# Gate/up products of the experts as whole float32 matmuls, in place of three float32r products of high and low parts

## Chip, cores and metric

The kernel runs on all 8 NeuronCores of one Trainium2 chip. Each core runs the same program on its own 128 rows of the output; every core has all 1024 rows of the input, so nothing is exchanged between cores. The metric is the time of one execution in microseconds on the device, that of the slowest core.

## What is computed

One block of a transformer: attention and then a mixture of experts, both behind a layer norm whose scale and shift come from a small vector c. All is float32.

```python
x = L0_attn_x                                   # (1, 1024, 256)
sa, ca, ga, sb, cb, gb = split(silu(c) @ wmod, 6)   # ga, gb: magnitude kept at 0.25 or more
h = layernorm(x) * (1 + ca) + sa
x = x + ga * attention(h)                       # 16 heads of 16, 4 groups of keys and values
h = layernorm(x) * (1 + cb) + sb
# experts: E = 8, hidden 256, inner 256, top 2
logits = h @ router_weight.T + router_bias
scores = softmax of the two largest logits, 0 elsewhere
gate_up = einsum('th,ehj->etj', h, gate_up_proj) + gate_up_proj_bias
gate, up = gate_up[..., ::2], gate_up[..., 1::2]
gate = minimum(gate, 7.0); up = clip(up, -7.0, 7.0)
act = (up + 1.0) * gate * sigmoid(1.702 * gate)
expert_out = einsum('eti,eih->eth', act, down_proj) + down_proj_bias
x = x + gb * einsum('te,eth->th', scores, expert_out)
```

All eight experts are computed for all 128 rows of a core; the scores weigh them. The change concerns the product h x gate_up_proj and what prepares it.

## The kernel before

The program gives every engine its own list of instructions, written out by hand; semaphores order them. There is no planner: what stands earlier in an engine's list runs earlier.

**Stages.** First come loads, the modulation vector, the layer norm of all 1024 rows, and the keys, values and queries. Then attention, one group of four heads after another: PE computes full-width scores for the row maxima (`half_scores`, L933), DVE takes each maximum (`half_max`, L678) and joins them (`split_shift`, L710 to L715), PE transposes the result into the queries (`shift_rows`, L952), ACT copies it (L479), PE computes scores again with keys on the partitions (`unit_scores`, L965), ACT takes exponentials (L488), and PE multiplies by the values (`values`, L981). The table BETWEEN fixes which of these steps PE puts between the units of scores. At the end of each group PE transposes the sums (`head_rows`, L989), and DVE divides by them (`normalise_heads`, L687 and L689). PE then transposes again (`attention_rows`, L994), DVE copies (`attention_columns`, L695), and the output projection follows (`project_out`, L1007). A short serial part gives x1, its layer norm (DVE L577 to L588, POOL L327), h2T, which is the modulated input of the experts, transposed (ACT L530, DVE L757), and the router's logits (PE L1090).

**Expert stage.** PE runs `gate_up(e)` for experts 0 to 5 in a row. Then for each expert e it runs `activation_rows(e)` (two transposes, L1120), `gate_up(e + 6)` as long as there is one, and `down(e - 1)` (L1129, two float32 matmuls of 256 columns that add to one PSUM bank). ACT takes the tanh (L540) and the scaled up part (L545) of each expert and copies the transposed activations (L552). DVE forms the gated products (L806, L814, L818). Biases of experts 0 to 4 are added into the banks ahead (L1072).

**Gate/up before.** The kernel splits both operands into a high part, rounded to float32r, and a low part, the rest. The product is then three matmuls for each of the two halves of the hidden dimension: high x high (L1104), high x low of the weights (L1105), and low of h2 x high (L1109). That makes six matmuls of 128x128 by 128x512 for an expert.

The high parts of the weights are made in 16 pieces of 128x512 (8 experts x 2 halves): pieces 0 to 7 by ACT (L502) at the places that HIGH_AT names between the exponentials, pieces 8 to 15 by DVE (L700): 8 and 9 after the last maxima, 10 to 12 after normalise_heads(1), and 13 to 15 after normalise_heads(2) and the first attention_columns. POOL subtracts to get the low parts (L369), four pieces early and twelve after its work on the gates. The same for h2: ACT L533, DVE L760, and DVE L763 for the low part. The low parts lie in a small buffer of their own and, from the fourth expert on, in the buffers of queries and keys that are no longer read.

**Loads.** SP issues all transfers in one queue (L267 to L308). Gate/up weights come in four transfers of 1 MB, two experts each. The first goes to gu_first; the three others go to the memory `early` that normalised x, hT and the key parts have left, so each waits until that is free. Then the down weights follow in two transfers of 1 MB: experts 0 to 3 into w_mod_b after its last reader (gates_full), experts 4 to 7 into gu_first after POOL's fourth subtraction (gu_lo). The output's transfer is last in this queue.

Of the kernel before, what the change touches and what calls it, by code (L numbers as in the profile page):

```python
# [8 lines left out]
F32 = mybir.dt.float32  # L9
# [7 lines left out]
P = 128  # L17
# [40 lines left out]
CAP = 2 * LIMIT / (1 + math.exp(-ALPHA * LIMIT))  # L58
GU_LOW_FIRST = 3


GU_HIGH_FIRST = 4
GU_HIGH_ACT = 8
HIGH_AT = {(0, 0, 0): (1,), (0, 0, 4): (2,), (0, 0, 7): (3,), (0, 1, 1): (4,), (0, 1, 4): (5,),
           (0, 1, 5): (6,), (1, 1, 0): (7,)}
EXPERT_BUFS = 4

HIGH_AT_DVE = ((8, 9), (10, 11, 12), (13, 14, 15))
GU_AHEAD = 6
# [7 lines left out]
def adaln_block(nc, first, x, wmod_a, wmod_b, wqkv, rows, wout, rwt, bgu, bdown, wgu, wdown, out):  # L77

    with ExitStack() as ctx:
# [33 lines left out]

        gu_high = sb("gu_high", [P, EXPERTS, C, 2 * INNER], F32R)
        gu_low_own = sb("gu_low_own", [P, GU_LOW_FIRST, C, 2 * INNER], F32R)

        down_raw = [w_mod_b[:, :, :].rearrange("p c (e n) -> p (c e) n", e=2), gu_first[:, :].rearrange("p (e n) -> p e n", e=4)]

# [63 lines left out]
        k_op = keys[:, :].rearrange("p (s t) -> p s t", s=SLOTS)  # L182
        h2_high, h2_low = (keys[:, i * D:(i + 1) * D].rearrange("p (c t) -> p c t", c=C) for i in range(2))
        size = C * 2 * INNER
        later = [queries[:, i * size:(i + 1) * size] for i in range(EXPERTS - GU_LOW_FIRST - 1)] + [keys[:, T:T + size]]
        gu_low = [gu_low_own[:, e, :, :] for e in range(GU_LOW_FIRST)] + [m.rearrange("p (c n) -> p c n", c=C) for m in later]

# [43 lines left out]
        bgu_step, bgu_ready = map(sem, ("bgu_step", "bgu_ready"))  # L231
        gu_hi, gu_hi_dve, gu_lo, h2_hi_act, h2_hi_dve, h2_lo = map(sem, ("gu_hi", "gu_hi_dve", "gu_lo", "h2_hi_act", "h2_hi_dve", "h2_lo"))
        gu_full, tanh_ready, up_scaled, glu_ready, up_ready, act_ready, aT_full, aT_ready = map(
# [30 lines left out]
        @block.sync  # L264
        def _(sp):
            def x_pair(tp):
                sp.dma_start(x_sb[:, 2 * tp:2 * tp + 2, :], x[:, 2 * tp:2 * tp + 2, :]).then_inc(x_in[tp], 16)  # L267

            sp.dma_start(first_sb[:, :], first).then_inc(first_in, 16)
            x_pair(0)  # L270
            x_pair(1)
            sp.dma_start(w_mod_a[:, :, :], wmod_a).then_inc(mod_a_in, 16)
            x_pair(2)
            x_pair(3)
            sp.dma_start(w_qkv[:, :, :], wqkv).then_inc(wqkv_in, 16)
            sp.dma_start(rows_all[:, :], rows.partition_broadcast(P)).then_inc(rows_in, 16)

            sp.wait_ge(bgu_zero, 1)
            sp.dma_start(b_gu_raw[0:EXPERTS, :], bgu).then_inc(bgu_in, 16)
            sp.dma_start(b_gu_raw[LOW_ROW:LOW_ROW + EXPERTS, :], bgu).then_inc(bgu_in, 16)  # L280
            sp.dma_start(rw_t[:, :, :], rwt).then_inc(rwt_in, 16)
            sp.dma_start(b_down[:, :], bdown).then_inc(bdown_in, 16)
            sp.dma_start(w_mod_b[:, :, :], wmod_b).then_inc(mod_b_in, 16)
            sp.dma_start(w_out[:, :, :], wout).then_inc(wout_in, 16)
            for i in range(EXPERTS // 2):
                if i == 1:

                    sp.wait_ge(xT_full, HALVES)
                if i == 2:

                    sp.wait_ge(q_full, 1)
                    sp.wait_ge(kv_full, HALVES)
                if i == 3:

                    sp.wait_ge(kx_full, SLOTS * HALVES)
                sp.dma_start(w_gu[i], wgu[:, 2 * i:2 * i + 2, :, :]).then_inc(gu_in[i], 16)
            n = EXPERTS // 2
            for i in range(2):
                if i == 0:

                    sp.wait_ge(gates_full, 2 * C)
                else:

                    sp.wait_ge(gu_lo, 2 * C)
                sp.dma_start(down_raw[i], wdown[:, i * n:(i + 1) * n, :]).then_inc(down_in[i], 16)

            sp.wait_ge(out_ready, 1)
            sp.dma_start(out, out_sb[:, :]).then_inc(stored, 16)  # L308
            sp.wait_ge(stored, 16)

        @block.gpsimd
        def _(pool):
# [40 lines left out]

            def gu_low_part(i):

                e, c = divmod(i, C)
                if i < GU_HIGH_ACT:
                    pool.wait_ge(gu_hi, i + 1)
                else:
                    pool.wait_ge(gu_hi_dve, i - GU_HIGH_ACT + 1)  # L360

                g = i - GU_LOW_FIRST * C
                if 0 <= g < G:
                    pool.wait_ge(max_full, HALVES * HPG * (g + 1))
                if G <= g < 2 * G:
                    pool.wait_ge(score_full, score_step(g - G + 1, 0, 0 if g - G else 1))
                if g == 2 * G:
                    pool.wait_ge(score_full, score_step(G, 0, 0))
                nc.gpsimd.tensor_tensor(gu_low[e][:, c, :], w_gu[e // 2][:, e % 2, c, :], gu_high[:, e, c, :].bitcast(F32),  # L369
                                        ALU.subtract).then_inc(gu_lo, 1)  # L370

            for i in range(GU_HIGH_FIRST):
                gu_low_part(i)


            pool.wait_ge(gates_evac, 1)
# [17 lines left out]
            nc.gpsimd.tensor_tensor(x_biased[:, :], x_sb[:, 0, :], out_bias[:, :], ALU.add).then_inc(x_biased_ready, 1)  # L394

            for i in range(GU_HIGH_FIRST, EXPERTS * C):
                gu_low_part(i)

# [3 lines left out]
        def _(act):  # L402
# [94 lines left out]

            def gu_high_part(i):

                e, c = divmod(i, C)  # L500
                act.wait_ge(gu_in[e // 2], 16)
                nc.scalar.copy(gu_high[:, e, c, :], w_gu[e // 2][:, e % 2, c, :]).then_inc(gu_hi, 1)  # L502

            shifted_queries(0, 0)
            gu_high_part(0)
            for (u, part), unit in BETWEEN.items():
                for kt in range(KT):
                    exponentials(u, kt, part)
                    if (u, part, kt) == (0, 1, 1):
                        act.wait_ge(gates_full, 2 * C)  # L510
                        nc.scalar.copy(gates_raw[:, :, :], ps[:, 6, :].rearrange("p (b d) -> p b d", b=2)).then_inc(gates_evac, 1)
                    for i in HIGH_AT.get((u, part, kt), ()):
                        gu_high_part(i)
                    if u and kt == 3:
                        attention_out(u - 1)
                    for what, *which in unit[kt]:
                        if what == "shift":
# [13 lines left out]
                                 bias=shift_b[:, 0:1]).then_inc(h2_act, 1)  # L531
            act.wait_ge(h2_act, 1)
            nc.scalar.copy(h2_high[:, 0, :], h2T[:, 0, :]).then_inc(h2_hi_act, 1)  # L533

# [39 lines left out]
        def _(dve):  # L574
# [121 lines left out]

            def gu_high_part(i):
                e, c = divmod(i, C)
                dve.wait_ge(gu_in[e // 2], 16)
                nc.vector.tensor_copy(gu_high[:, e, c, :], w_gu[e // 2][:, e % 2, c, :]).then_inc(gu_hi_dve, 1)  # L700

            def split_shift(step, u, part):
# [16 lines left out]
            for n in range(H):  # L719
# [11 lines left out]
                if n == 3 * HPG + 1:  # L731
                    normalise_heads(0)
            for i in HIGH_AT_DVE[0]:
                gu_high_part(i)
            dve.wait_ge(gates_ready, 1)
            nc.vector.reciprocal(inverse_gate[:, :], gates[:, 1, :]).then_inc(inverse_ready, 1)
            for u in range(1, G - 1):
                normalise_heads(u)
                if u == G - 2:
                    attention_columns(0)  # L740
                for i in HIGH_AT_DVE[u]:
                    gu_high_part(i)
            normalise_heads(3)
# [14 lines left out]
                                    ALU.add).then_inc(h2_dve, 1)  # L758
            dve.wait_ge(h2_dve, 1)
            nc.vector.tensor_copy(h2_high[:, 1, :], h2T[:, 1, :]).then_inc(h2_hi_dve, 1)  # L760
            dve.wait_ge(h2_hi_act, 1)
            dve.wait_ge(h2_hi_dve, 1)
            nc.vector.tensor_tensor(h2_low[:, :, :], h2T[:, :, :], h2_high[:, :, :].bitcast(F32), ALU.subtract).then_inc(h2_lo, 1)  # L763

# [68 lines left out]
        def _(pe):  # L833
# [260 lines left out]
            def gate_up(e):  # L1094
# [3 lines left out]

                pe.wait_ge(gu_lo, (e + 1) * C)
                if e == 0:  # L1100
                    pe.wait_ge(h2_hi_act, 1)
                    pe.wait_ge(h2_hi_dve, 1)
                for c in range(C):
                    nc.tensor.matmul(ps[:, bank, :], h2_high[:, c, :], gu_high[:, e, c, :], start=False, stop=False)  # L1104
                    nc.tensor.matmul(ps[:, bank, :], h2_high[:, c, :], gu_low[e][:, c, :], start=False, stop=False)  # L1105
                if e == 0:
                    pe.wait_ge(h2_lo, 1)
                for c in range(C):
                    last = nc.tensor.matmul(ps[:, bank, :], h2_low[:, c, :], gu_high[:, e, c, :], start=False, stop=(c == C - 1))  # L1109
                last.then_inc(gu_full, 1)  # L1110
# [92 lines left out]
```

## Time and profile before

| | us |
|---|---|
| time, median of 3 runs (91.97 to 92.02) | 92.00 |
| time of the profiled execution | 92.22 |
| its span, first to last instruction, slowest core | 89.7 |
| spans of the 8 cores | 88.6 to 89.7 |
| PE busy | 82.5 |
| DVE busy | 60.5 |
| ACT busy | 48.5 |
| POOL busy | 42.8 |

The profile is one execution, taken on the slowest core. PE is TensorE (PEld its loads of the stationary operand, which overlap the matmuls), DVE VectorE, ACT ScalarE, POOL GpSimd, SP SyncE. L12 is line 12 of the kernel. A float32 matmul appears as two records, a float32r matmul as one. Matmuls are pipelined, so the duration of a single record is longer than the distance to the next one; the chain of work gives each piece only the time that it adds. The engines' busy times overlap; what counts is the chain that ends last.

### The profile page before, as it was taken

The numbers are of one execution on the slowest core, as the hardware profiler recorded it, in microseconds if no ns is written. First come the engines' busy times: TensorE is split into PE (matmuls) and PEld (weight loads), VectorE is DVE, ScalarE is ACT, GpSimd is POOL, SyncE is SP. The second block draws the span as 40 slices with busy tenths as digits, with TensorE's granted clock in tenths as the row PEclk, the third lists the DMA queues.
The fourth block names the chain that finished last, engine by engine and source line by source line (L and its number), as shares of the span: only waits on it lengthen the run. The fifth ranks groups of instructions, "written<-read, shape, count | busy, mean of one in ns | idle before, by whom it ended". The sixth has DMA issues, their size and how long they took to land.

```text
span 89.7 us, 1932 instructions; the slowest of 8 cores (88.6 to 89.7 us)
## 1 busy us (share of the span) xinstructions
PE 82.5 (92%) x677; PEld 67.6 (75%) x677; DVE 60.5 (67%) x166; ACT 48.5 (54%) x114; POOL 42.8 (48%) x46
## 2 busy tenths in 40 slices
PE   5999997998979999999999999969999999999980
PEld 5999996977858987777676648747787776788850
DVE  0523877398898599969988997784584992347210
ACT  5000159495686599988659988611235514437310
POOL 7920526000099948999999889897200000000000
DMA  1899999999999400698000000000000000000001
GB/s 45 68 199 364 277 203 283 353 290 362 332 296 321 157 18 0 230 354 336 22 0 0 0 7 0 0 4 7 0 0 0 0 0 0 0 4 0 0 0 58
DMA packets 2649, 10.30 MB, mean 115 GB/s; under 512 B 440, under 2 KB 704, under 8 KB 1744
## 3 DMA queue, kind: packets, MB, share of 16 engines
q1 hardware_dynamic: 2640, 10.18, 37.7%
q8 instruction: 5, 0.08, 0.4%
q14 instruction: 4, 0.03, 0.1%
HBM read 10.05 MB, written 0.13 MB: 114 GB/s over the span
## 4 chain that ended last, share of the span: by engine, by line
PE 58%; DMA 12%; DVE 10%; ACT 9%; SPq 5%; issue 2%; ACTq 0%
DMA rows_all<-in_rows 12%; PE ps L965 8%; PE ps L1129 8%; PE ps L981 7%; PE ps L933 5%; PE ps L1104 4%; PE ps L1109 4%; PE ps L1105 4%; DVE neg_half L678 4%; SPq L267 4%; DVE gu_high L700 3%; ACT probs L488 3%; PE ps L882 2%; PE ps L1120 2%; PE ps L1072 2%
## 5 line engine op out<-in xcount | busy, mean ns | idle before, releaser
L678 DVE TENSOR_REDUCE neg_half<-ps 128x1 f32<-128x512 f32 x32 | 20.4, 684 | 2.6 <-PE ps L933 2.5
L488 ACT ACTIVATE probs<-ps 128x512 f32<-128x512 f32 (+1 forms) x40 | 18.7, 526 | 3.7 <-PE ps L965 3.1
L965 PE MATMUL ps<-queries,keys 128*128 128x512 f32 (+1 forms) x40 | 13.9, 410 | 0.4 <-ACT probs L488 0.4
L843 PE MATMUL ps<-warm 128*128 128x128 f32 x82 | 12.9, 322 | 1.0 <-DVE warm L613 1.0
L843 PEld LDWEIGHTS ps<-warm 128*128 128x128 f32 x82 | 12.4, 237 | 1.1 <-DVE warm L613 1.0
L933 PE MATMUL ps<-keys,queries 128*128 128x512 f32 x32 | 11.5, 422 | 0.4 <-ACT queries L448 0.4
L369 POOL TENSOR_TENSOR queries<-early,gu_high 128x512 fp32r<-128x512 f32 x8 | 10.8, 1376 | 1.1 <-DVE gu_high L700 1.1
L965 PEld LDWEIGHTS ps<-queries,keys 128*128 128x128 f32 x40 | 7.3, 189 | 3.7 <-ACT probs L488 2.0
L981 PE MATMUL ps<-probs,v_op 128*32 128x128 f32 x256 | 8.4, 275 | 0.0
L981 PEld LDWEIGHTS ps<-probs,v_op 128*32 128x32 f32 x256 | 6.6, 109 | 1.6 <-issue 1.1
L700 DVE CAST gu_high<-early 128x512 fp32r<-128x512 f32 x8 | 7.4, 970 | 0.0
L552 ACT COPY probs<-ps 128x256 f32<-128x256 f32 x8 | 3.0, 372 | 8.0 <-PE ps L1120 7.9
L327 POOL TENSOR_TENSOR rstd<-var_eps,minus_half 128x2 f32<-128x2 f32 (+1 forms) x5 | 3.7, 735 | 7.6 <-DVE var_eps L584 7.6
L806 DVE SCALAR_TENSOR_TENSOR probs<-probs,ps 128x256 f32<-128x256 f32 x8 | 3.3, 417 | 5.5 <-ACT probs L545 5.5
L933 PEld LDWEIGHTS ps<-keys,queries 128*128 128x128 f32 x32 | 5.8, 188 | 1.4 <-DVE keys L671 0.6
L412 ACT ACTIVATE early<-x_sb,minus_mean,rstd 128x256 f32<-128x256 f32 x4 | 2.3, 603 | 8.1 <-DVE minus_mean L601 8.1
L1104 PE MATMUL ps<-gu_high,keys 128*128 128x512 f32 x16 | 6.5, 405 | 0.0
L369 POOL TENSOR_TENSOR gu_low_own<-gu_first,gu_high 128x512 fp32r<-128x512 f32 x4 | 5.1, 1282 | 1.6 <-ACT gu_high L502 1.5
L337 POOL TENSOR_SCALAR b_gu_raw<-b_gu_raw 40x256 f32<-40x256 f32 x1 | 0.9, 855 | 9.2 <-PE ps L933 9.2
L577 DVE BATCH_NORM_STATS2 stats<-x_sb 128x6 f32<-128x256 f32 x8 | 3.0, 415 | 3.3 <-DMA x_sb<-in_x 3.3
L1109 PE MATMUL ps<-gu_high,keys 128*128 128x512 f32 x16 | 5.0, 396 | 0.0
L882 PE MATMUL ps<-w_qkv,early 128*128 128x128 f32 x32 | 4.1, 281 | 0.7 <-DMA w_qkv<-in_wqkv 0.6
(144 smaller groups left out, 166.5 us busy)
## 6 DMA issues: line engine op xcount, KB each, us to landing
early<-in_wgu SPq DMA_DIRECT2D x3, 1024.0 KB, 9.4
x_sb<-in_x SPq DMA_DIRECT2D x4, 256.0 KB, 7.8
w_mod_b<-in_wmod_b SPq DMA_DIRECT2D x1, 1024.0 KB, 11.7
gu_first<-in_wgu SPq DMA_DIRECT2D x1, 1024.0 KB, 14.6
w_mod_b<-in_wdown SPq DMA_DIRECT2D x1, 1024.0 KB, 6.2
gu_first<-in_wdown SPq DMA_DIRECT2D x1, 1024.0 KB, 7.9
w_mod_a<-in_wmod_a SPq DMA_DIRECT2D x1, 512.0 KB, 8.1
w_qkv<-in_wqkv SPq DMA_DIRECT2D x1, 384.0 KB, 9.8
```

The lines of the kernel that those rows point to most:

```text
L369: nc.gpsimd.tensor_tensor(gu_low[e][:, c, :], w_gu[e // 2][:, e % 2, c, :], gu_high[:, e, c, :].bitcast(F32), ALU.subtract).then_inc(gu_lo, 1)
L488: nc.scalar.activation(probs[:, quad % PROB_BUFS, kt % 4, cols], ps[:, MAX_BANKS + n % SCORE_BANKS, cols], ACT.Exp, scale=1.0 / HD).then_i ...
L678: nc.vector.tensor_reduce(neg_half[:, n, half:half + 1], ps[:, at % MAX_BANKS, :], AXIS_X, ALU.max, negate=True).then_inc(max_done, 1)
L700: nc.vector.tensor_copy(gu_high[:, e, c, :], w_gu[e // 2][:, e % 2, c, :]).then_inc(gu_hi_dve, 1)
L843: nc.tensor.matmul(ps[:, bank, 0:P], warm[:, :], warm[:, :], start=True, stop=True)
L882: last = nc.tensor.matmul(ps[:, 4 + half, at:at + 2 * KV], hT[:, c, t * P:(t + 1) * P], w_qkv[:, c, D:QKV], start=(c == 0), stop=(c == C - 1))
L933: nc.tensor.matmul(ps[:, at % MAX_BANKS, :], q_max[:, g, i, :], k_op[:, g // 2, half * BLK:(half + 1) * BLK], start=True, stop=True).then_ ...
L965: nc.tensor.matmul(ps[:, MAX_BANKS + n % SCORE_BANKS, cols], k_op[:, u // 2, kt * P:(kt + 1) * P], q_exp[:, u, heads, :].rearrange("p i t ...
L981: last = nc.tensor.matmul(ps[i * VW:(i + 1) * VW, 6, 0:P], v_op[:, kt, u, :], probs[:, quad % PROB_BUFS, j, i * P:(i + 1) * P], start=(kt ...
L1104: nc.tensor.matmul(ps[:, bank, :], h2_high[:, c, :], gu_high[:, e, c, :], start=False, stop=False)
L1109: last = nc.tensor.matmul(ps[:, bank, :], h2_low[:, c, :], gu_high[:, e, c, :], start=False, stop=(c == C - 1))
L1129: last = nc.tensor.matmul(ps[:, 0, 0:D], actT[:, e % 2, c, :], w_down(e)[:, c, :], start=False, stop=(e == EXPERTS - 1 and c == IC - 1))
```

## The change

Every expert's gate/up product now multiplies h2T and the weights as they are, in float32: two matmuls an expert in place of six. The copies into high parts (8 on ACT, 8 on DVE), the 16 subtractions on POOL, and the three operations on h2 go, and so do gu_high, gu_low and the semaphores. PE waits for the transfer of the weights instead. The second block of down weights gets a buffer of its own, down_last. Its transfer waits for nothing and stands ahead of the first block's in the queue.

```diff
-GU_LOW_FIRST = 3
-GU_HIGH_FIRST = 4
-GU_HIGH_ACT = 8
-HIGH_AT = {(0, 0, 0): (1,), (0, 0, 4): (2,), (0, 0, 7): (3,), (0, 1, 1): (4,), (0, 1, 4): (5,),
-           (0, 1, 5): (6,), (1, 1, 0): (7,)}
-HIGH_AT_DVE = ((8, 9), (10, 11, 12), (13, 14, 15))
...
-        gu_high = sb("gu_high", [P, EXPERTS, C, 2 * INNER], F32R)
-        gu_low_own = sb("gu_low_own", [P, GU_LOW_FIRST, C, 2 * INNER], F32R)
-        down_raw = [w_mod_b[:, :, :].rearrange("p c (e n) -> p (c e) n", e=2), gu_first[:, :].rearrange("p (e n) -> p e n", e=4)]
+        down_last = sb("down_last", [P, EXPERTS // 2, IC * D])
+        down_raw = [w_mod_b[:, :, :].rearrange("p c (e n) -> p (c e) n", e=2), down_last[:, :, :]]
...
@@ SP
-            for i in range(2):
+            for i in (1, 0):
                 if i == 0:
                     sp.wait_ge(gates_full, 2 * C)
-                else:
-                    sp.wait_ge(gu_lo, 2 * C)
                 sp.dma_start(down_raw[i], wdown[:, i * n:(i + 1) * n, :]).then_inc(down_in[i], 16)
@@ POOL
-            for i in range(GU_HIGH_FIRST):
-                gu_low_part(i)
...
-            for i in range(GU_HIGH_FIRST, EXPERTS * C):
-                gu_low_part(i)
@@ ACT
-            gu_high_part(0)
...
-                    for i in HIGH_AT.get((u, part, kt), ()):
-                        gu_high_part(i)
...
-            act.wait_ge(h2_act, 1)
-            nc.scalar.copy(h2_high[:, 0, :], h2T[:, 0, :]).then_inc(h2_hi_act, 1)
@@ DVE
-            for i in HIGH_AT_DVE[0]:
-                gu_high_part(i)
...
-                for i in HIGH_AT_DVE[u]:
-                    gu_high_part(i)
...
-            dve.wait_ge(h2_dve, 1)
-            nc.vector.tensor_copy(h2_high[:, 1, :], h2T[:, 1, :]).then_inc(h2_hi_dve, 1)
-            dve.wait_ge(h2_hi_act, 1)
-            dve.wait_ge(h2_hi_dve, 1)
-            nc.vector.tensor_tensor(h2_low[:, :, :], h2T[:, :, :], h2_high[:, :, :].bitcast(F32), ALU.subtract).then_inc(h2_lo, 1)
@@ PE, gate_up(e)
-                pe.wait_ge(gu_lo, (e + 1) * C)
-                if e == 0:
-                    pe.wait_ge(h2_hi_act, 1)
-                    pe.wait_ge(h2_hi_dve, 1)
+                pe.wait_ge(gu_in[e // 2], 16)
                 for c in range(C):
-                    nc.tensor.matmul(ps[:, bank, :], h2_high[:, c, :], gu_high[:, e, c, :], start=False, stop=False)
-                    nc.tensor.matmul(ps[:, bank, :], h2_high[:, c, :], gu_low[e][:, c, :], start=False, stop=False)
-                if e == 0:
-                    pe.wait_ge(h2_lo, 1)
-                for c in range(C):
-                    last = nc.tensor.matmul(ps[:, bank, :], h2_low[:, c, :], gu_high[:, e, c, :], start=False, stop=(c == C - 1))
+                    last = nc.tensor.matmul(ps[:, bank, :], h2T[:, c, :], w_gu[e // 2][:, e % 2, c, :], start=False,
+                                            stop=(c == C - 1))
                 last.then_inc(gu_full, 1)
```

## Rows read from the trace of the kernel before

**Rows 1.** The two dies: median span, mean granted TensorE clock.
```profile
die 0 (median of its cores): 89.0 us, clock 1.000
die 1 (median of its cores): 89.2 us, clock 1.000
```

**Rows 2.** Page, part 1: busy us of each engine (share of span) xinstructions.
```profile
PE 82.5 (92%) x677; PEld 67.6 (75%) x677; DVE 60.5 (67%) x166; ACT 48.5 (54%) x114; POOL 42.8 (48%) x46
```

**Rows 3.** Stretches: length, busy PE PEld DVE ACT POOL, clock, DMA share, GB/s.
```profile
27.00:36.80 9.80, 9.51 (x57) 8.16 (x58) 8.24 (x22) 7.86 (x22) 8.10 (x7) 1.00 0.34 116
65.50:87.20 21.70, 21.61 (x103) 17.08 (x102) 11.56 (x40) 9.02 (x26) 0.00 (x0) 1.00 0.00 0
```

**Rows 4.** Chain that ended last, in order: start us, us, engine, line.
```profile
56.05 0.02 issue
...
57.15 2.83 DVE gu_high L700 x3
...
64.99 0.58 PE ps L1090 x4
...
67.07 0.23 PE ps L1104
...
68.01 0.47 PE ps L1109 x2
68.47 0.23 PE ps L1104
...
81.04 0.86 PE ps L1129 x4
81.91 0.22 PE ps L1120 x2
...
85.38 1.74 PE ps L1129 x8
```

**Rows 5.** PE's waits from 22 us, six entries: total us, times, longest.
```profile
PE ps L994 <- DVE attn L689: 0.7, 1, 0.7
...
PE ps L965 <- ACT probs L488: 0.4, 2, 0.2
...
PE ps L1007 <- DVE attnT L695: 0.2, 1, 0.2
```

**Rows 6.** Around 36 us: two chain pieces, DVE, DVE and PE timelines.
```profile
26.95 0.14 issue
...
35.32 0.52 ACT gu_high L502
...
30.87 5.09 DVE L678 TENSOR_REDUCE neg_half<-ps 128x1 f32<-128x512 f32 x8 [0.23 <-PE ps L933]
...
36.25 0.16 DVE L715 TENSOR_REDUCE qx<-max_parts 128x4 f32<-128x8 f32 x1
...
36.68 0.60 PE L952 MATMUL ps<-first_sb,qx 128*128 128x128 f32 x4
```

**Rows 7.** Forms in 64 to 90 us: shapes xcount, busy us, mean ns, idle.
```profile
L1129 PE MATMUL ps<-w_mod_b,probs 128*128 128x256 f32 x16 | 4.1, 379 | 0.0
...
L1129 PEld LDWEIGHTS ps<-w_mod_b,probs 128*128 128x128 f32 x16 | 2.8, 190 | 0.3
```

**Rows 8.** Timelines of PE and ACT; the page's group of DVE's products.
```profile
59.27 0.30 PE L989 MATMUL ps<-first_sb,attn_raw 128*128 128x128 f32 x1
...
64.94 0.30 ACT L533 CAST keys<-attn_raw 128x128 fp32r<-128x128 f32 x1
...
L806 DVE SCALAR_TENSOR_TENSOR probs<-probs,ps 128x256 f32<-128x256 f32 x8 | 3.3, 417 | 5.5 <-ACT probs L545 5.5
```

**Rows 9.** Timelines of POOL and SP (DMA issues); a transfer's time to landing.
```profile
62.81 0.57 POOL L327 TENSOR_TENSOR rstd<-var_eps,minus_half 128x1 f32<-128x1 f32 x1 [0.48 <-DVE var_eps L584]
...
17.86 6.67 SPq L296 DMA_DIRECT2D early<-in_wgu  x3
...
early<-in_wgu SPq DMA_DIRECT2D x3, 1024.0 KB, 9.4
```

More of the change, by code:

```diff
@@ L182, in adaln_block @@
         k_op = keys[:, :].rearrange("p (s t) -> p s t", s=SLOTS)
[L183 to L186, printed above, removed]
         x_biased, out_bias, x1 = (x_sb[:, t, :] for t in (1, 2, 3))
@@ L231, in adaln_block @@
         bgu_step, bgu_ready = map(sem, ("bgu_step", "bgu_ready"))
-        gu_hi, gu_hi_dve, gu_lo, h2_hi_act, h2_hi_dve, h2_lo = map(sem, ("gu_hi", "gu_hi_dve", "gu_lo", "h2_hi_act", "h2_hi_dve", "h2_lo"))
         gu_full, tanh_ready, up_scaled, glu_ready, up_ready, act_ready, aT_full, aT_ready = map(
@@ L352, in _ @@
             pool.wait_ge(pick_ready, 1)
[L354 to L370, printed above, removed]
-            for i in range(GU_HIGH_FIRST):
-                gu_low_part(i)
             pool.wait_ge(gates_evac, 1)
@@ L496, in attention_out @@
                 nc.scalar.copy(attn_raw[:, u % 2, 0:P], ps[:, 6, 0:P]).then_inc(attn_evac, 1)
[L498 to L502, printed above, removed]
             shifted_queries(0, 0)
-            gu_high_part(0)
             for (u, part), unit in BETWEEN.items():
@@ L695, in attention_columns @@
                 nc.vector.tensor_copy(attnT[:, c, :], ps[:, 7, 0:P]).then_inc(misc_free, 1)
[L697 to L700, printed above, removed]
             def split_shift(step, u, part):
```

## The prediction

> **What bounds the kernel now.** I began with the spans and granted clocks of the two dies: medians 89.0 and 89.2 us, both at 1.000 [rows 1], so neither is slowed, and the profiled core (89.7 us) may stand for all. The busy line comes next: PE 82.5 us, DVE 60.5, ACT 48.5, POOL 42.8 [rows 2]. An average hides the stages, so I cut the span. In 65.5 to 87.2 us PE is busy 21.61 of 21.70 us, POOL not at all, ACT 9.02, DVE 11.56 [rows 3]. That is the expert stage, and it is PE's alone.
>
> The chain of work that ended last says the same in order of time: from the first gate/up matmul at 64.99 + 0.58 = 65.57 us to the last down matmul at 85.38 + 1.74 = 87.12 every piece is PE's, without a wait. The second expert's gate/up starts at 67.07 (four pieces of 0.23 us and a pair of 0.47), the third's at 68.47: 1.40 us for six matmuls, 0.233 each. One expert's down product is four records in 0.86 us [rows 4].
>
> In attention, before it, three engines matter. Between 30.87 and 36 us DVE takes eight maxima in a row without a gap (0.64 us each), while ACT alternates exponentials with copies into gu_high [rows 6]. The list of what PE waited for from 22 us on has six entries of 0.7 down to 0.2 us, 2.7 us in all; 0.4 of it is put down to the exponentials [rows 5]. The high/low work of the experts runs on ACT, DVE and POOL in this stage, so what its removal can return is small unless these waits name it.
>
> **The change part by part.** The sum is made against the profiled run: span 89.7, time 92.22, so 2.5 us lie around the span. The median of the three runs is 92.00; I carry the difference over to it.
>
> PE, removed: 8 experts x 6 matmuls of 512 columns in float32r. At 1.40 us an expert that is 11.2 us [rows 4].
>
> PE, added: 8 x 2 matmuls of 512 columns in float32. The trace has no such form. The nearest is the down product: float32 on both sides, 256 columns, two matmuls an expert that appear as four records (16 of these for the first four experts [rows 7]). A record takes 0.86/4 = 0.215 us; the eight of the last two experts take 1.74, 0.2175 each [rows 4]. With twice the columns I take twice that, 0.43 us, and four records an expert: 1.72 us, 13.8 us for eight. Loads of the stationary operand don't show in it: a load record is 190 ns by its mean [rows 7], it fits beside a record of 0.215 us already, and there will be four an expert where there were six. Difference: 1.72 - 1.40 = 0.32 us an expert, 2.6 us in all.
>
> The bounds of this term. Below: a float32 record of 128 columns (the transposes, two in 0.22 us [rows 4]) takes 0.11, one of 256 takes 0.215, a factor of 1.95; with that factor again a record is 0.42 us, an expert 1.68 and the term 2.2. Above: float32r at 512 columns costs 0.233 us, 0.455 ns a column, while the float32 record, if it is two passes over 256 columns, runs at 0.215/512 = 0.42 ns. If float32 at full width has the slower pace, a record is 0.466 us, an expert 1.86, the term 3.7. I keep the middle, doubled from float32's own row, which is nearest in format and differs in width alone.
>
> The Trainium skill balances old and new differently. By "TensorE: Matmul & The Clock Gate" (Back-to-back issue gap) a warm matmul follows the last one after N/2.4 + 2.5 ns, 216 ns at 512 columns; by "FP8 and Floating Point Precision" (TensorE Precision Notes) a true float32 product makes four passes. An estimate from these pages is 8 x 6 x 0.216 = 10.4 us before and 8 x 2 x 4 x 0.216 = 13.8 after, +3.4 us. The trace measures 0.233 where the page has 0.216, so there the measurement decides.
>
> Does all of the 2.6 us reach the end? PE is the chain throughout the stage, so nothing hides it as long as the others stay ahead, and a slower gate/up only gives them time: before its eight products (0.42 us each) DVE sits idle for 5.5 us already, waiting for ACT, which waits for PE [rows 8]. Behind the last gate/up nothing is changed.
>
> Start of the expert stage: PE loses its waits for the high copies of h2 and for h2_low. But the first gate/up stands behind the router's matmuls (64.99 + 0.58 us [rows 4]), which need h2T itself, and the later of the two copies starts at 64.94 [rows 8], beside them. Worth nothing; if it had still held the first matmul, 0.1 us. PE gains a wait for the weights' transfer, and behind it is queued all of PE's expert work. The last of these three transfers is issued by 17.86 + 6.67 = 24.5 us and lands 9.4 us later by their median [rows 9], some 30 us ahead of its use. Worth nothing; that cover would have to go entirely before it costs.
>
> DVE: three casts into gu_high, 57.15 to 59.98, stand ahead of the last head group's reciprocal [rows 4]. PE's transpose for it runs from 59.27 to 59.57 [rows 8]. After an earlier transpose the chain has 0.02 us until the reciprocal [rows 4]. So without the casts it starts at about 59.6 in place of 59.98: 0.3 to 0.4 us, not 2.83, since the transpose is late next. Everything up to the end hangs on it; I take 0.3. The five other casts lie between 49 and 55.5 us, where no entry of PE's waits names them or what follows them: nothing.
>
> ACT: eight copies of about 0.5 us. Three of them, of which the last is at 35.32 [rows 6], stand in the chain, 1.5 us, which looks like the gain. But PE goes on to the transposes of the second shift, and they need DVE's four small reductions behind the eight maxima; the last ends at 36.25 + 0.16 = 36.41. PE followed an earlier one after 0.14 us, so the transposes can start at 36.55, and they started at 36.68 [rows 6]: 0.1 us, DVE is late next. Bounds: nothing, if their place in PE's queue holds them; 0.5 us, if PE's earlier issue brings the maxima forward too. I take 0.1.
>
> POOL: sixteen subtractions, off the chain; the last ends ahead of the reciprocal deviation of x1, before which POOL sits idle 0.48 us [rows 9]. Nothing.
>
> SP: the second down block no longer waits for gu_lo. It moves to just behind the last gate/up transfer, about 11 us earlier, into a buffer of its own, and runs beside transfers that nobody needs before the expert stage. The first block is now queued behind one more issue and still waits for the gates; it is used only behind six experts' gate/up. POOL issues no transfer. Nothing. Fewer semaphores and instructions may move the 2.5 us around the span by 0.1 or 0.2, either way.
>
> Sum: +2.6 - 0.3 - 0.1 = +2.2 us. Span 91.9, profiled time 94.4, median 94.2.
>
> **The rivals.**
> Float32 streams at the slower pace of float32r. For it: no row explains 0.455 against 0.42 ns a column. Against it: the steady 0.215. 92.0 + 3.7 - 0.4 = 95.3.
>
> Attention returns more. For it: pipelined records hide gaps shorter than themselves. Against it: in 27 to 36.8 us PE is busy 9.51 of 9.80 us [rows 3]. With ACT's upper bound (0.5), as much again up to the last transpose, and 0.3 there, 1.3 us come back in place of 0.4: 93.3.
>
> The other side, not slower: the relieved engines give PE back all its listed waits, 2.7 us [rows 5]: 92.0 + 2.6 - 2.7 = 91.9. It decides once 2.4 us come back. Against it, most of these waits are direct answers (PE transposes, DVE or ACT copies, PE goes on) with no removed work in them.
>
> The clock falls. PE will stream from 65 us to the end for 24 us in place of 21.6. Against it: clock 1.00 through a stage as dense as that, on both dies [rows 1, 3]. Were a tenth of it lost over 24 us, that is 24/9 = 2.7 us more: 96.9. The Trainium skill ("TensorE: Matmul & The Clock Gate", Seeing it yourself) has dense matmuls on three cores of a die lower the clock to 13/16; by that page the estimate would be 24 x 3/13 = 5.5 us more. The trace does not agree: eight dense cores show 1.000.
>
> The change doesn't do what it says: two records for an expert in place of four. 8 x (0.86 - 1.40) = -4.3, so 87.3. The four records of a down product speak against it.
>
> **How the numbers follow.** The forecast, 0.79: 94.2, between 93.5 (term 2.2, return 0.7) and 94.7 (return 0.1 or 0.2, 0.2 around the span). Slower pace 0.09, more return 0.06, lower clock 0.02, not slower 0.03, two records 0.01. The range reaches to the cases on both sides of the forecast, 93.3 to 95.3. A measurement of this kernel can tell about 0.2% (0.18 us) from no change. Faster 0.02, same 0.02, slower 0.96.
>
> **What would show it.** 32 gate/up records 0.43 us apart, 1.72 us an expert; from the first gate/up to the last down 21.55 + 2.6 = 24.2 us; its start near 65.2 in place of 65.57; the last reciprocal right behind its transpose; the second shift's transposes near 36.55. Records 0.466 us apart speak for the slower pace, a start before 64.7 for more return, a granted clock under 1.0 for the fourth rival. I am wrong if PE has new idle time in the expert stage, or if that stage starts later than now.

## The result, and the profile after the change

The changed kernel is slower: both intervals lie above 1. Against 92.01 us, the first comparison gives 94.08 us as median and a ratio of 1.0198 (95% interval 1.0153 to 1.0243). A second one, of six runs beside 17 of the kernel before, gives 93.46 against 92.11 us and 1.0136 (1.0109 to 1.0163). In some runs of both kernels single cores or a die show a lower granted clock and a longer span; the ratios leave out the clearly disturbed ones, and the first median, of four runs, is still lifted by them. Over both comparisons, without the slowest run (99.57 us), nine runs are 93.22 to 94.51 us, with the middle at 93.48. The forecast was 94.2 us, or +2.2; I take +1.4 to +1.8 as measured.

The profiled execution took 93.65 us with a span of 91.8 us, so 1.85 us lie around the span, where there were 2.5. Both dies, for [rows 1]:

```profile
die 0 (median of its cores): 91.7 us, clock 0.999
die 1 (median of its cores): 90.8 us, clock 1.000
```

The busy line, for [rows 2]. POOL lost half of its work, DVE and ACT 7 and 4 us; PE gained 2:

```profile
PE 84.6 (92%) x661; PEld 64.4 (70%) x661; DVE 53.3 (58%) x156; ACT 44.7 (49%) x105; POOL 21.8 (24%) x30
```

The two stretches of [rows 3], the second one as long as the expert stage now is (columns as there). PE is busy 24.23 of 24.30 us:

```profile
27.00:36.80 9.80, 9.43 (x58) 8.28 (x59) 8.26 (x22) 5.87 (x17) 3.23 (x3) 1.00 0.84 249
65.00:89.30 24.30, 24.23 (x88) 14.21 (x87) 11.43 (x39) 8.99 (x26) 0.00 (x0) 1.00 0.00 1
```

The chain of work that ended last, in order of time (start, us, engine and line), for [rows 4]:

```profile
36.34 0.14 issue
36.48 0.63 PE ps L885 x4
...
59.44 0.02 issue
59.46 0.19 DVE rden L634
...
64.56 0.58 PE ps L1023 x4
65.14 6.97 PE ps L1034 x16
...
74.17 1.72 PE ps L1034 x4
...
81.00 0.86 PE ps L1055 x4
...
87.50 1.74 PE ps L1055 x8
```

Four experts' gate/up, 16 records, stand in 6.97 us without a wait; one expert's four records in 1.72. The stage runs from 65.14 to 87.50 + 1.74 = 89.24 us: 24.10 us, where it was 21.55. The forms, for [rows 7] (shapes xcount, busy us, mean ns, idle before): the load of the stationary operand keeps its 190 ns, and now has 0.43 us of matmul beside it. The 24 records here and the 8 of the first two experts are the 32 that were foretold.

```profile
L1034 PE MATMUL ps<-early,attn_raw 128*128 128x512 f32 x24 | 11.1, 592 | 0.0
L1034 PEld LDWEIGHTS ps<-early,attn_raw 128*128 128x128 f32 x24 | 4.5, 190 | 4.5 <-issue 4.4
...
L1034 PE MATMUL ps<-gu_first,attn_raw 128*128 128x512 f32 x8 | 3.7, 603 | 0.0
```

What PE waited for from 22 us on, for [rows 5] (total, times, longest); the wait for DVE's last reduction has come up from 0.6 to 1.0, those for the last division and for the exponentials went down from 0.7 and 0.4:

```profile
PE ps L885 <- DVE qx L657: 1.0, 2, 0.7
...
PE ps L927 <- DVE attn L636: 0.4, 1, 0.4
...
PE ps L898 <- ACT probs L446: 0.2, 1, 0.2
PE ps L940 <- DVE attnT L642: 0.2, 1, 0.2
```

For [rows 6] and [rows 8], PE's timeline and then DVE's. The transposes of the second shift start 0.15 us after DVE's reduction ends (36.17 + 0.16), and the last reciprocal starts 0.04 us behind PE's transpose (59.12 + 0.30):

```profile
36.48 0.63 PE L885 MATMUL ps<-first_sb,qx 128*128 128x128 f32 x4 [0.33 <-DVE qx L657]
...
59.12 0.30 PE L922 MATMUL ps<-first_sb,attn_raw 128*128 128x128 f32 x1
```

```profile
36.17 0.16 DVE L657 TENSOR_REDUCE qx<-max_parts 128x4 f32<-128x8 f32 x1
...
59.46 0.18 DVE L634 RECIPROCAL rden<-ps 128x4 f32<-128x4 f32 x1 [2.37 <-PE ps L922]
```

For [rows 9], SP's transfers; the second down block now goes out at 24.51 us:

```profile
17.85 6.62 SPq L282 DMA_DIRECT2D early<-in_wgu  x3
24.51 0.43 SPq L288 DMA_DIRECT2D down_last<-in_wdown  x1
34.16 0.33 SPq L288 DMA_DIRECT2D w_mod_b<-in_wdown  x1
```

Start times in one trace also hold the core's own luck with the first loads. So for all kernels of this study I read the same four moments on all eight cores, counted from the core's first row maximum on DVE (near 22.5 us), and took the median of the eight. "Start" is the first operation of the router on DVE, which waits for the matmul right ahead of the first gate/up; "stage" is from there to the output's multiplication.

| kernel | second shift's transposes | last reciprocal | start | stage | end of span |
|---|---|---|---|---|---|
| before | 13.58 | 36.82 | 42.52 | 21.54 | 66.63 |
| changed | 13.48 | 36.44 | 42.17 | 24.09 | 68.82 |
| a2_pe_only | 13.60 | 36.82 | 42.53 | 24.09 | 69.18 |
| a3_act_back | 13.61 | 36.55 | 42.27 | 24.09 | 68.93 |
| a4_casts_moved | 13.61 | 36.53 | 42.26 | 21.53 | 66.35 |
| c2_dve_back | 13.50 | 36.46 | 42.18 | 24.09 | 68.84 |
| a6_down_late | 13.48 | 36.46 | 42.18 | 24.09 | 68.84 |
| b1_before_short | 13.51 | 36.74 | 42.38 | 21.52 | 66.47 |
| b3_again | 13.51 | 36.41 | 42.07 | 21.53 | 66.17 |
| a5_high_only | 13.62 | 36.54 | 42.27 | 15.87 | 60.71 |

By this table the change is +2.55 us in the stage, -0.35 ahead of it, +2.2 in the span. The times say less than +2.2: that gap is the one open question behind the prediction, and about half of the experiments are about it.

### The profile page after: what moved, and what is told of

Read it like the earlier page. It is cut to its first block, busy times and chain, and to the rows that moved or that the text cites. A ratio compares the mean times of both kernels' runs of the same rounds, so it can differ in the third digit from the quotient of the medians.

```text
span 91.8 us, 1854 instructions; the slowest of 8 cores (90.3 to 91.8 us)
## 1 busy us (share of the span) xinstructions
PE 84.6 (92%) x661; PEld 64.4 (70%) x661; DVE 53.3 (58%) x156; ACT 44.7 (49%) x105; POOL 21.8 (24%) x30
## 4 chain that ended last, share of the span: by engine, by line
PE 70%; DMA 9%; DVE 9%; ACT 4%; issue 3%; SPq 1%
PE ps L1034 15%; DMA w_mod_a<-in_wmod_a 9%; PE ps L914 9%; PE ps L1055 8%; PE ps L898 8%; DVE neg_half L625 6%; PE ps L866 5%; PE ps L815 4%; PE ps L770 4%; PE ps L885 2%; PE ps L1046 2%; PE ps L1005 2%; PE ps L785 2%; PE ps L940 1%; PE ps L953 1%
## 5 line engine op out<-in xcount | busy, mean ns | idle before, releaser
L1034 PE MATMUL ps<-early,attn_raw 128*128 128x512 f32 x24 | 11.1, 592 | 0.0
L1034 PEld LDWEIGHTS ps<-early,attn_raw 128*128 128x128 f32 x24 | 4.5, 190 | 4.5 <-issue 4.4
L487 ACT ACTIVATE probs<-ps 128x256 f32<-128x256 f32 x8 | 3.1, 387 | 4.0 <-PE ps L1034 4.0
L634 DVE RECIPROCAL rden<-ps 128x4 f32<-128x4 f32 x4 | 0.7, 180 | 7.2 <-PE ps L922 7.2
L815 PEld LDWEIGHTS ps<-w_qkv,early 128*128 128x128 f32 x32 | 3.7, 192 | 0.9 <-issue 0.5
L1055 PE MATMUL ps<-w_mod_b,probs 128*128 128x256 f32 x16 | 4.1, 380 | 0.0
```

The costliest lines, as they stand in the source:

```text
L815: last = nc.tensor.matmul(ps[:, 4 + half, at:at + 2 * KV], hT[:, c, t * P:(t + 1) * P], w_qkv[:, c, D:QKV], start=(c == 0), stop=(c == C - 1))
L1034: last = nc.tensor.matmul(ps[:, bank, :], h2T[:, c, :], w_gu[e // 2][:, e % 2, c, :], start=False, stop=(c == C - 1))
L1055: last = nc.tensor.matmul(ps[:, 0, 0:D], actT[:, e % 2, c, :], w_down(e)[:, c, :], start=False, stop=(e == EXPERTS - 1 and c == IC - 1))
```

## The experiments

### The changed kernel again (a1_after)

> The changed kernel again, for a narrower interval. My theory (the expert stage costs 8 x 0.32 us more on PE, attention gives back 0.4 us): 2.1 to 2.3 us over the kernel before, 1.023 to 1.025 of its time, every core at a granted clock of 1.000. The rival, that the longer dense stage lowers the clock now and then: cores at 0.99 or less in some runs, with spans of 92.5 us or more on those cores alone. A third account, that the stretch around the span became shorter with fewer instructions: time less span near 1.8 us in every run, against 2.5 in the kernel before, and the ratio nearer 1.018.

93.46 us, ratio 1.0136 (1.0109 to 1.0163), not the 1.023 of the theory. Time less the longest span is 1.82 to 1.86 us in every run; in the 17 runs of the kernel before beside it, 2.12 to 2.97. The third account holds, +2.2 us in the span and -0.7 around it. No core of these runs has a granted clock under 0.997, so the rival of a lower clock has nothing to explain here.

### PE's part alone (a2_pe_only)

```diff
-        down_raw = [w_mod_b[...], gu_first[...]]
+        down_last = sb("down_last", [P, EXPERTS // 2, IC * D])
+        down_raw = [w_mod_b[...], down_last[:, :, :]]
...
-                (six float32r matmuls for an expert)
+                pe.wait_ge(gu_in[e // 2], 16)
+                for c in range(C):
+                    last = nc.tensor.matmul(ps[:, bank, :], h2T[:, c, :], w_gu[e // 2][:, e % 2, c, :], start=False, ...)
```

> Only PE's part of the change: two float32 matmuls for each expert, while ACT, DVE and POOL still make all high and low parts, which nobody reads; the second down block has its own buffer but its transfer waits as before. My theory: the expert stage starts at 65.5 to 65.6 us as before (the last reciprocal again waits behind three casts, 0.3 to 0.4 us, and the second shift's transposes come 0.1 us later), then runs 24.1 us; span 0.4 us over that of the changed kernel, 94.3 to 94.6 us. Rival, more comes back from attention than 0.4 us: the stage starts at 66 us or later, time 95 us or more. If the helpers had no weight at all: the stage starts at 65.1 us.

93.79 us, ratio 1.0169 (1.0140 to 1.0198), 0.33 us over the changed kernel. The table shows the same: start 42.53 as before, stage 24.09. The last reciprocal again stands behind the casts (DVE's timeline):

```profile
56.86 2.84 DVE L701 CAST gu_high<-early 128x512 fp32r<-128x512 f32 x3
59.62 0.17 DVE L688 RECIPROCAL rden<-ps 128x4 f32<-128x4 f32 x1
```

So the helpers' work was worth 0.36 us together, not more. The time expected was 94.3 to 94.6, the one measured is lower by the same 0.7 us around the span: 1.75 to 1.82, though all of ACT's, DVE's and POOL's lists are as before. So the short stretch comes with what changed in PE's list.

### ACT's copies put back (a3_act_back)

```diff
+HIGH_AT = {(0, 0, 0): (1,), (0, 0, 4): (2,), ...}
...
+            gu_high_part(0)
...
+                    for i in HIGH_AT.get((u, part, kt), ()):
+                        gu_high_part(i)
```

> The changed kernel with the eight copies of ACT put back at their old places, into a buffer nobody reads; nothing on DVE or POOL. My theory: the second shift's transposes (L885 in the changed kernel) start 0.1 us later, near 36.6 us, and the whole rest moves by that; 0.1 us slower than the changed kernel. Rival, ACT's copies in the chain weigh what the chain gives them (three of 0.5 us): 1 to 1.5 us slower. Rival, their place in PE's queue hides them: 0.0.

93.71 us, ratio 1.0181 (1.0137 to 1.0225), so the times alone can't tell 0.1 us. The table can: transposes 0.13 us later, start and end of the span 0.10 us later. PE's timeline:

```profile
36.70 0.60 PE L897 MATMUL ps<-first_sb,qx 128*128 128x128 f32 x4
```

Three copies that fill 1.5 us of the chain are worth 0.1.

### The last casts moved from DVE to ACT (a4_casts_moved)

```diff
-           (0, 1, 5): (6,), (1, 1, 0): (7,)}
+           (0, 1, 5): (6,), (1, 1, 0): (7,), (1, 1, 7): (13, 14), (2, 1, 3): (15,)}
-HIGH_AT_DVE = ((8, 9), (10, 11, 12), (13, 14, 15))
+HIGH_AT_DVE = ((8, 9), (10, 11, 12), ())
...
```

> The kernel before, with the last three casts (pieces 13 to 15) moved from DVE to places on ACT where it stood idle (before 47 us and near 51 us). PE's six matmuls for each expert stay. My theory: the last reciprocal starts directly behind its transpose, 0.3 to 0.4 us earlier, 91.6 to 91.8 us, faster than both kernels. If the cast's place is worth its whole duration, 2.8 us: 89.2 us. If the casts delay exponentials on ACT that PE waits for: 92.0 us or more, and PE's first waits after 45 us grow by 0.5 us.

Ratio 0.9977 (0.9947 to 1.0007), from nine runs of 91.51 to 92.86 us with the median at 91.79 us: the times alone don't tell it from the kernel before. The profiled span is 0.28 us shorter (table), with the last reciprocal 0.29 us earlier. ACT's timeline, where two casts fit into a place that was idle, and DVE's:

```profile
45.65 1.14 ACT L504 CAST gu_high<-early 128x512 fp32r<-128x512 f32 x2
...
48.75 0.64 ACT L504 CAST gu_high<-early 128x512 fp32r<-128x512 f32 x1
```

```profile
59.49 0.18 DVE L689 RECIPROCAL rden<-ps 128x4 f32<-128x4 f32 x1 [2.37 <-PE ps L991]
```

The place of these three casts was worth 0.3 us of the span, not 2.8.

### DVE's casts put back, without POOL (c2_dve_back)

```diff
...
+            for i in HIGH_AT_DVE[0]:
+                gu_high_part(i)
...
+                for i in HIGH_AT_DVE[u]:
+                    gu_high_part(i)
```

> The changed kernel with the eight casts of DVE back at their old places, without any subtraction on POOL. My theory: alone, a cast takes 0.41 us and not 0.95, so the last three end near 58.3 us, before PE's transpose at 59.1, and the last reciprocal starts at 59.4 to 59.5 as in the changed kernel: cost 0. Then the 0.3 us that the removal gave back came through POOL's subtractions that slowed the casts. Rival, the casts are slow by themselves: 0.95 us each, reciprocal at 59.7 or later, 0.3 us slower.

94.58 and 93.33 us, two runs, too few to tell 0.3 us; the table can. The reciprocal stays where it was (36.46 against 36.44), and the end too. DVE's timeline on core 3, then that line's durations (min, median, max, in ns), here and in the kernel before:

```profile
56.97 1.09 DVE L649 CAST gu_high<-early 128x512 fp32r<-128x512 f32 x3
59.42 0.18 DVE L636 RECIPROCAL rden<-ps 128x4 f32<-128x4 f32 x1 [1.37 <-PE ps L933]
```

```profile
L649 DVE CAST gu_high<-early x8: 416/419/420, 48.9 to 57.6; 128x512 fp32r<-128x512 f32 x8
...
L700 DVE CAST gu_high<-early x8: 413/948/1564, 49.1 to 58.5; 128x512 fp32r<-128x512 f32 x8
```

The same three casts that took 2.83 us in [rows 4] take 1.09 us when POOL doesn't subtract, and end 1.4 us before they could be in the way. So the 0.3 us came back because the subtractions went, not the casts. The Trainium skill ("SBUF — State Buffer", Who interferes with whom) says that a DVE cast in a two-port mode and a GpSimd instruction hold the same pair of ports in turn, each for its whole length. The durations agree, 0.42 us alone against a median of 0.95 beside POOL; no row here shows the ports themselves.

### The down transfers late again (a6_down_late)

```diff
-            for i in (1, 0):
-                if i == 0:
-                    sp.wait_ge(gates_full, 2 * C)
+            for i in (0, 1):
+                sp.wait_ge(gates_full, 2 * C)
```

> The changed kernel with the down transfers in the old order and both behind gates_full, so the block into down_last is issued near 35 us in place of 25. My theory: all transfers are over long before their use either way; no change, 93.4 us. Rival, the early transfer slows others or PE's reads: 0.3 us or more faster than the changed kernel.

93.53 us, ratio 1.0130 (1.0074 to 1.0186); in the table no moment differs by more than 0.02 us. SP's timeline on the profiled core, read here for its order alone:

```profile
37.40 0.33 SPq L286 DMA_DIRECT2D w_mod_b<-in_wdown  x1
37.77 0.43 SPq L286 DMA_DIRECT2D down_last<-in_wdown  x1
```

Sending the second block later, behind the gates, costs and gains nothing.

### PE's list shorter (b1_before_short)

```diff
+        class Once: ...    # wait_ge(semaphore, value) only if PE has not waited for that value before
...
         def _(pe):
+            pe = Once(pe)
```

> The kernel before, with PE's list shorter: a wait is left out where PE has already waited for the same semaphore at that value or a higher one (174 separate wait instructions become 49); order and work are the same. In the first four experiments time less span is 2.3 to 3.0 us where PE has six matmuls for each expert and 1.8 us where it has two, whatever the helpers do, and only the former show a sixth instruction load of 16 KB on queue 8, most often 1 to 2 us after the last instruction. My theory: that sixth load of PE's list holds the end of the program up; here it disappears, time less span is 1.8 us, span as before or up to 0.3 us less, 91.2 to 91.5 us. Rival, the stretch depends on what kind of matmul PE runs at the end: it stays 2.3 to 3.0 us, 92.0 us.

In the built program PE keeps its 447 matmul instructions, and its instructions that only wait fall from 129 to 42; one of them can hold two waits, and the 174 and 49 above are nearer the count of single waits. Ratio 0.9891 (0.9841 to 0.9941), from runs of 91.00, 91.11 and 91.65 us; the three others, 94.62 to 94.68 us with one core each at a granted clock of 0.963, are not in it. The span is 0.16 us shorter in the table (66.63 to 66.47). Time less span is 1.75 to 1.82 us in all six, with PE's six float32r matmuls for each expert. The stretch around the span doesn't hang on the kind of matmul, then, but on something in PE's list that changes with the waits left out. The record of the transfers shows what is missing. From 88 to 93.5 us on core 0 of the kernel before, whose span ends at 89.1 (queue, packets, MB, share; q1 is the output):

```profile
q1 hardware_dynamic: 104, 0.09, 4.9%
q8 instruction: 1, 0.02, 1.5%
```

That packet of queue 8 starts at 91.0 us. The page counts five such loads, as it counts within the span. On the eight cores of that run a sixth one starts at 90.3 to 91.4 us on five, at 86.9 on one, and none is in the record of the other two. The same stretch of core 0 in the shorter list:

```profile
q1 hardware_dynamic: 117, 0.10, 5.6%
```

### PE's list longer, twice (b2_after_long, c1_after_66)

```diff
             for e in range(GU_AHEAD):
                 gate_up(e)
+                if e == 2:
+                    for done in (...36 semaphores...):
+                        pe.wait_ge(done, ...)
...
             down(EXPERTS - 1)
+            for done in (...40 semaphores; 30 in the second kernel...):
+                pe.wait_ge(done, ...)
```

> The changed kernel with 76 waits added to PE's list, all long since met: 36 behind the third expert's gate/up, 40 at the very end, while the output is on its way. My theory of the sixth load: PE's list is as long as before again, the sixth load is back, time less span rises from 1.8 to 2.3 us or more, 94.0 us or more, with the expert stage unchanged at 24.1 us. Rival (kind of matmul): 1.8 us stays, 93.4 us. If the waits themselves take time behind the end of PE's work, the span grows with them, not the stretch around it.

> The changed kernel with 66 met waits in PE's list in place of the 76 of b2_after_long (36 behind the third expert's gate/up, 30 at the very end). With 76 the sixth load came at 88 to 90.5 us, before the output's transfer was over, so nothing waited for it, and the span grew by 0.4 us; with none it never came. My theory: the load is asked for when PE reaches a fixed place in its list, so ten waits fewer put it later, on or behind the last instruction, as in the kernel before; where it comes after the end, time less span is over 2.0 us. Rival, time less span depends on the kind of matmul: 1.8 us on every run whether the load is there or not.

Both missed, with medians of 94.48 and 93.90 us. The sixth load did come back, on all eight cores of both, but not at the end: at 88.3 to 90.5 us with 76 waits, at 87.9 to 89.1 with 66, so not later with fewer. The second kernel, 88 to 92 us on core 0, whose span ends at 91.9:

```profile
q1 hardware_dynamic: 144, 0.13, 10.3%
q8 instruction: 1, 0.02, 1.9%
```

Time less span stayed short, 1.74 to 1.85 and 1.87 to 1.91 us. The ratios are 1.0252 (1.0199 to 1.0305) and 1.0178 (1.0128 to 1.0229), and with 76 waits the span itself is 0.3 us longer, while the stage stays at 24.09 us. A sixth load inside the span costs nothing around it, then. That a load behind the end is what costs 0.7 us fits these numbers, but I didn't manage to bring one back on purpose. Nor is it the length alone. Built, PE's list is 95,552 bytes in the kernel before, 93,440 in the changed one and 89,984 in the short list, but 95,936 and 95,616 with the 76 and 66 waits: these two are at least as long as the list before, and the stretch is short. Shown is that leaving met waits out of the list before takes the 0.7 us away, and that PE's part of the change does too, not through which step.

### Casts moved and list shorter (b3_moved_short, b3_again)

```diff
(both of the above, on the kernel before)
```

> Both together on the kernel before: the last three casts moved to ACT (0.3 us measured in spans) and the shorter list for PE. My theory: the two add, 0.3 + 0.6 us, 91.0 to 91.3 us, faster than both kernels. Rival: no sum, if the list had nothing to do with the stretch around the span; 91.7 us.

> The kernel before with the casts moved and the shorter list once more, for a narrower interval. My theory: 0.9 us faster than the kernel before, 0.990 of its time, 91.1 us, with time less span at 1.8 us in every run. Rival: one of the two effects doesn't repeat, and the ratio is 0.994 or more.

Ratios 0.9890 (0.9815 to 0.9965) and 0.9850 (0.9809 to 0.9891); the five runs counted in the second are 90.78 to 91.07 us. The two gains add: 0.46 us in the span (66.63 to 66.17), of which the casts alone gave 0.28 and the list alone 0.16, and 0.7 around it. This version is faster than both kernels, by 1.1 us than the one before and by 2.5 than the changed one.

### The product of the high parts alone (a5_high_only)

```diff
-                    (high x high, high x low, low x high)
+                    last = nc.tensor.matmul(ps[:, bank, :], h2_high[:, c, :], gu_high[:, e, c, :], start=False, stop=(c == C - 1))
...
```

> The kernel before with only the product of the two high parts, two float32r matmuls for each expert; the two products with low parts, the subtractions on POOL and h2_low are left out, so the result has float32r's precision. It shows how far PE alone bounds the expert stage. If PE were the bound down to the end, the stage would be 8 x 0.93 = 7.5 us shorter than before. My theory: it stops earlier, since the gated product of the first expert waits for the router's scores (near 69 us) and DVE then needs 1.19 us for each expert: 69 + 8 x 1.19 + 2 = 80.5 us to the last down matmul, 6.5 us shorter, 85 to 86 us in all. If PE were not the bound in this stage, 92 us.

86.24 and 87.23 us, ratio 0.9402 (0.9330 to 0.9474). The second down block has its own buffer here, as in the change. Stage 15.87 us, 5.7 us shorter where PE's saving is 7.5. The chain on core 1:

```profile
64.16 0.60 PE ps L1081 x4
...
67.05 0.14 DVE half_score L785
...
67.22 0.84 ACT probs L539 x2
...
69.57 0.41 PE ps L1109 x2
...
78.88 1.74 PE ps L1118 x8
...
80.64 0.42 DVE attn_raw L821
```

PE is off the chain for 4.8 us: from the end of the router's matmuls (64.76) it runs over DVE's scores (the last at 67.05) and ACT's scaled parts to the first transpose at 69.57, where PE takes it back to the end. The moment of 80.6 us came out as expected, but by another way: no row of DVE's products is in the chain behind 69.57, PE's downs are.

## Why the prediction was right, and which term was off

**What bounds the stage.** Right. PE holds the chain in both kernels, and 8 x 0.32 us of more work on it lengthened the stage by 2.55 us (24.09 - 21.54). No idle time came up on PE in the stage.

**The price of a form the trace didn't have.** Right at the middle of its bounds: doubled from the down product's row, 0.43 us a record, 1.72 us an expert, measured 6.97/16 = 0.436 for the first sixteen with the pipeline's first fill, and 1.72 for each later expert. The slower pace (0.466) is refuted. The estimate from the Trainium skill ("TensorE: Matmul & The Clock Gate", Back-to-back issue gap), +3.4 us for the stage, misses on the old side as [rows 4] had it: its 216 ns is 233 in this kernel. Its new side, 13.8 us, agrees with the 8 x 1.72 measured.

**DVE's casts, 0.3.** Right in size and in what is late next (the transpose). a4_casts_moved gives 0.29 us, c2_dve_back adds what the prediction didn't say, that it was POOL's subtractions that made them long enough to be in the way.

**ACT's copies, 0.1.** Right. Counted from the first maximum, the changed kernel's transposes start 0.10 us earlier (13.58 to 13.48). Putting the copies back moves them by 0.13 us and the end by 0.10 to 0.11. The 36.48 of the trace is on a core whose first maximum is itself 0.11 us earlier, so it stands for 36.59 where 36.55 was worked out.

**Waits, transfers, h2's parts: nothing.** Right for the transfers (a6_down_late) and for the rest: the start comes 0.35 us earlier, no more than the last reciprocal (0.38), and the stage grows by 2.55 us where PE's records give 2.56.

**The 2.5 us around the span.** This is the term that was mis-sized. The prediction said 0.1 or 0.2 us either way; it went from 2.5 to 1.8 in the middle of the runs, so -0.7. PE's list lost 32 of its 447 matmul instructions and a few waits, and with them the sixth load of instructions behind the end; that this load is the cause is argued, not shown. With -0.7 in place of 0 the sum is +1.5, and 93.5 us: what nine runs have in their middle. The forecast of 94.2 us was too high by that 0.7. That 93.5 us still lies in the range is in part luck: its lower end, 93.3 us, stood for more return from attention, which did not come, and the time alone would have spoken for that rival.

**The rivals.** More return from attention: refuted, a2_pe_only puts the whole of it at 0.36 us. Not slower: refuted by that too. The lower clock: not needed, since the six runs of the second comparison show no core under 0.997 and are slower all the same. Two records in place of four: refuted by the forms, 32 records.

## What to carry to other kernels

Where one engine holds the chain through a stage, weigh every saving on the others against what is late next, and expect tenths: 21 us of POOL, 7 of DVE and 4 of ACT were worth 0.36 us here against 2.55 us on PE. A form that the trace lacks was best priced here from a row of the same format at another width. And look at the time less the span: here, leaving waits that were already met out of PE's list took 0.7 us off it, as much as PE's longest wait, with the order of the work unchanged.

## What I had not expected of the hardware

Which instructions PE's list holds changed the time outside of everything that the page shows. The loads of queue 8 are 16 KB each. With six of them in the profiled execution, the last most often 1 to 2 us behind the last instruction, time less span is 2.1 to 3.0 us, 2.5 in the middle (32 of the 33 runs of the kernel before that the later ratios count); with five in the profiled execution it is 1.74 to 1.87 in every run of eight kernels (the changed one, the two short lists and all others but a4_casts_moved, b2_after_long and c1_after_66). One run of the kernel before had 1.76 us and was the fastest of all of them, 91.06 us; the fastest of a4_casts_moved, 91.51 us, had 1.81. So the same list can go either way. The Trainium skill ("Runtime: NRT & Kernel Launch", Instruction fetch mechanics) says that an engine's instructions come in blocks of 16 KiB, 256 to a block, which its sequencer fetches while it runs the one before, and that this is mostly hidden. The size agrees with these loads (0.10 MB in six); hidden are those within the span, by b2_after_long and c1_after_66, while the 0.7 us stand beside one that starts behind it.

An expert's float32 matmuls at 512 columns run at 0.43 us a record, 0.42 ns for each column and pass if a record is two passes (nothing here counts them), while float32r's single record costs 0.455 ns a column. Six float32r matmuls for the product in high and low parts (1.40 us) are 19% cheaper than two in float32 (1.72 us); with equal paces, and two passes a record, it would be 25% (6 passes in place of 8).
